# Products that nobody reads, issued on TensorE ahead of each stage and inside the joins of an eight-layer kernel

### Which function is being tuned?

```python
x = _layernorm(x + _L0_attn_ref(...))    # causal attention, 8 heads, gated
x = _layernorm(x + _L0_ffn_ref(...))     # 8 experts, top 2
x = _layernorm(x + _L1_attn_ref(...))    # full attention, 16 heads
x = _layernorm(x + _L1_ffn_ref(...))     # two layers of windowed attention and gated GELU
x = _layernorm(x + _L2_attn_ref(...))    # linear attention
x = _layernorm(x + _L2_ffn_ref(...))     # token mix
x = _layernorm(x + _L3_attn_ref(...))    # gated delta rule, 8 heads
x = _layernorm(x + _L3_ffn_ref(...))     # 32 experts, router
```

### What was edited?

A helper issues float32 products of the identity with the identity repeated four times (128 x 512 results) into a PSUM bank that is free at that place. Their results are overwritten and no semaphore counts them. They are issued before TensorE's first wait in every stage, before the wait of each group in every join except the first, after the last group of the joins without `layernorm`, twice at each of the eight ramp positions of the two windowed attentions (ahead of the position's waits), and before one inner wait of the delta gates. In all that is some 245 products: 4 to 12 at the start of a stage, 13 in a plain join, 10 in the one without a norm of the residual, 16 in each `layernorm` join, 16 in each ramp.

```diff
@@ -75,6 +75,12 @@
         for s in self.spent:
             sp.sem_clear(s)
         self.spent = []
+
+
+def stay_busy(core, bank, count):
+
+    for _ in range(count):
+        core.nc.tensor.matmul(bank[:], core.identity[:], core.identity[:].unsqueeze(1).broadcast_to([P, T, P]))
 
 
 def join(core, name, load=False, add_branch=True, rms=None, scale=None, scale_plus=0.0, shift=False, layernorm=None,
@@ -347,12 +353,15 @@
                                      start=False, stop=True).then_inc(half_shifted, 1)
 
                 if layernorm:
+                    stay_busy(core, core.banks[0], 4)
                     pe.wait_ge(step_loaded, 16)
                     for g in range(2):
                         shift_half(g)
                 for g in range(B if to_chan else 0):
                     if layernorm and g + 2 < B:
                         shift_half(g + 2)
+                    if not load:
+                        stay_busy(core, core.banks[g], 3 if layernorm else 2 if g or not residual_norm else 5)
                     if own_operand:
                         pe.wait_ge(operand_ready, g + 1)
                         if layernorm:
@@ -363,6 +372,8 @@
                         tick = nc.tensor.transpose(core.banks[g][:, n * P:(n + 1) * P], operand[:, i, :],
                                                    core.identity[:])
                     tick.then_inc(transposed, 1)
+                if to_chan and not layernorm:
+                    stay_busy(core, core.banks[7], 2)
 
 
 def at_least(engine, semaphore, value):
@@ -495,6 +506,7 @@
 
             @block.tensor
             def _(pe):
+                stay_busy(core, free_bank, 4)
                 if gates:
                     pe.wait_ge(constants_loaded, n_constants)
                     for t in range(TILES):
@@ -765,6 +777,7 @@
 
             @block.tensor
             def _(pe):
+                stay_busy(core, gate_bank, 4)
                 pe.wait_ge(loaded, 32)
                 for t in range(TILES):
                     tick = nc.tensor.matmul(gate_bank[:, bass.ts(t, X)], core.xn_chan[:, bass.ts(t, P)], w_gate[:])
@@ -925,6 +938,7 @@
 
             @block.tensor
             def _(pe):
+                stay_busy(core, y_bank, 6)
                 pe.wait_ge(loaded, 16 * len(names))
                 for t in range(TILES):
                     tick = nc.tensor.matmul(y_bank[:, bass.ts(t, X)], core.xn_chan[:, bass.ts(t, P)], w_router[:])
@@ -1148,6 +1162,7 @@
                         tick = nc.tensor.matmul(out_bank[:, bass.ts(t, P)], attn_t[:, t, :], w_out[:])
                     tick.then_inc(out_ready, 1)
 
+                stay_busy(core, t_bank, 6)
                 pe.wait_ge(first_loaded, 16 * FIRST)
                 pe.wait_ge(constants_ready, 2)
                 project(0)
@@ -1341,6 +1356,7 @@
 
             @block.tensor
             def _(pe):
+                stay_busy(core, v_banks[0], 4)
                 pe.wait_ge(loaded, 16 * len(loads))
                 with pe.Fori(0, B // PLACES) as turn:
                     for u in range(PLACES):
@@ -1636,6 +1652,8 @@
                     tick.then_inc(pv_ready, 1)
 
                 def position(b, n, end):
+                    if n < 0:
+                        stay_busy(core, pv_bank, 2)
                     if n == 0:
                         pe.wait_ge(loaded, 16 * (len(loads) - 1))
                         pe.wait_ge(mask_ready, 1)
@@ -1667,6 +1685,7 @@
                                                     start=(pair == 0), stop=(pair == PAIRS - 1))
                         tick.then_inc(out_ready, 1)
 
+                stay_busy(core, pv_bank, 12)
                 pe.wait_ge(w_loaded, 16)
                 run(pe, position)
 
@@ -1823,6 +1842,7 @@
 
             @block.tensor
             def _(pe):
+                stay_busy(core, y_banks[0], 4)
                 pe.wait_ge(loaded, 16 * len(loads))
                 give_credit(pe, y_ready)
                 with pe.Fori(0, B // 2) as turn:
@@ -1943,10 +1963,12 @@
 
             @block.tensor
             def _(pe):
+                stay_busy(core, core.banks[0], 4)
                 pe.wait_ge(loaded, 48)
                 for t in range(TILES):
                     tick = nc.tensor.matmul(core.banks[0][:, bass.ts(t, 2 * H)], core.xn_chan[:, bass.ts(t, P)], w_ab[:])
                 tick.then_inc(ab_ready, 1)
+                stay_busy(core, core.banks[1], 8)
                 pe.wait_ge(decay_ready, 1)
                 nc.tensor.transpose(core.banks[1][:, 0:P], gate[:].rearrange("p h t -> p (h t)"), core.identity[:]
                                     ).then_inc(row_ready, 1)
@@ -2323,6 +2345,7 @@
                     if mid: result(mid, 1)
                     if new: measure(new, 2)
 
+                stay_busy(core, k_bank, 8)
                 pe.wait_ge(constants_ready, 3)
                 windows(pe, window)
```

### What does the profiler show before the change?

The page is one execution under the profiler, slowest core; times in us unless marked ns, Lnnn a source line. Parts: engine busy times, 40 slices in busy tenths (PEclk is TensorE's granted clock), DMA queues, the critical chain, the costliest instruction groups (busy, mean ns, idle before and its releaser), DMA issues. The chain is left out here.

```text
span 2821.6 us, 46128 instructions
## 1 busy us (share of the span) xinstructions
PE 2413.4 (86%) x15017; PEld 1634.1 (58%) x15017; DVE 1637.6 (58%) x3353; ACT 1206.5 (43%) x3255; POOL 704.4 (25%) x640
## 2 busy tenths in 40 slices
PE   6997996999999968997699865459999999999676
PEld 3554664455555534554356534348888888888544
DVE  2555444555555557774477645546767666666523
ACT  4553222655555535553355324224444444444212
POOL 1001001000000027761577421123332223323100
PEclk9998997999999978998699976579999999999868
DMA  0000000000000000000000000010000000000000
GB/s 25 5 4 1 23 22 4 5 4 4 4 4 4 4 26 1 0 0 10 27 1 0 3 9 16 4 42 35 32 5 34 34 1 34 34 34 1 0 18 15
DMA packets 22682, 37.16 MB, mean 13 GB/s; under 512 B 5632, under 2 KB 15904, under 8 KB 20544
## 3 DMA queue, kind: packets, MB, share of 16 engines
q1 hardware_dynamic: 22592, 36.06, 3.9%
HBM read 34.61 MB, written 1.18 MB: 13 GB/s over the span
## 5 line engine op out<-in xcount | busy, mean ns | idle before, releaser
L696 DVE TENSOR_REDUCE full_neg_max<-psum 128x2 f32<-128x1024 f32 x128 | 156.8, 1225 | 96.6 <-PE psum L531 95.7
L2358 ACT COPY delta_defect<-psum 128x512 f32<-128x512 f32 x160 | 93.8, 586 | 263.5 <-PE psum L2225 263.3
L2225 PE MATMUL psum<-delta_system,delta_inverse 128*128 128x128 f32 x1280 | 176.1, 280 | 16.4 <-DVE delta_inverse L2495 12.9
L2236 PE MATMUL psum<-delta_inverse,delta_defect 128*128 128x128 f32 x1280 | 174.1, 279 | 16.5 <-ACT delta_defect L2358 16.5
L2236 PEld LDWEIGHTS psum<-delta_inverse,delta_defect 128*128 128x128 f32 x1280 | 157.7, 191 | 38.7 <-ACT delta_defect L2358 36.6
L651 ACT ACTIVATE full_probs<-psum,full_neg_max 128x512 f32<-128x512 f32 x256 | 174.4, 691 | 2.4 <-DVE full_neg_max L696 2.4
L2225 PEld LDWEIGHTS psum<-delta_system,delta_inverse 128*128 128x128 f32 x1280 | 155.3, 191 | 30.1 <-DVE delta_inverse L2495 29.7
L2495 DVE SCALAR_TENSOR_TENSOR delta_inverse<-delta_inverse,psum 128x512 f32<-128x512 f32 x160 | 109.1, 682 | 109.6 <-PE psum L2236 109.6
L2453 DVE SCALAR_TENSOR_TENSOR delta_kq<-psum,delta_w_conv,delta_kq 128x511 f32<-128x511 f32 (+2 forms) x192 | 142.9, 745 | 41.7 <-ACT delta_kq L2335 40.5
L545 PEld LDWEIGHTS psum<-identity,full_probs 128*128 128x128 f32 x1024 | 112.1, 140 | 94.9 <-issue 89.3
L701 DVE COPY full_probs_t<-psum 128x512 f32<-128x512 f32 x128 | 88.5, 692 | 129.1 <-PE psum L545 129.1
(11 more groups left out here) (386 smaller groups left out, 5717.0 us busy)
## 6 DMA issues: line engine op xcount, KB each, us to landing
delta_product<-decay_rows SPq DMA_DIRECT2D x8, 1024.0 KB, 5.5
delta_decay<-decay_rows SPq DMA_DIRECT2D x8, 1024.0 KB, 7.5
experts_w<-in_w_experts SPq DMA_DIRECT2D x8, 384.0 KB, 3.1
full_w_land<-in_w_attn SPq DMA_DIRECT2D x8, 256.0 KB, 2.6
delta_w_in<-in_w_in SPq DMA_DIRECT2D x8, 256.0 KB, 2.5
local_w_qkv<-in_w_qkv_local SPq DMA_DIRECT2D x2, 768.0 KB, 4.5
x_tok<-in_tokens SPq DMA_DIRECT2D x4, 256.0 KB, 2.8
causal_w_land<-in_w_attn SPq DMA_DIRECT2D x4, 256.0 KB, 2.6
```

The lines of the kernel that those rows point to most:

```text
L696: nc.vector.tensor_reduce(neg_max[:, s % STEPS, :], score_banks[s % 2][:, :, 0:width(s)], AX_X, ALU.max, negate=True).then_inc(max_ready, 1)
L2225: tick = nc.tensor.matmul(defect_bank[:, bass.ts(t, P)], x[:, t, :], w[:, t, :])
L2236: tick = nc.tensor.matmul(r_bank[:, bass.ts(t, P)], defect[:, t, :], x[:, t, :])
```

### What were the times without the change?

| what | value |
| --- | --- |
| time, median of 3 | 2823.99 us |
| profiled execution: time, span | 2823.35 us, 2821.6 us |
| mean granted TensorE clock | 0.920 |
| TensorE busy | 2413.4 us (86%) |
| VectorE busy | 1637.6 us (58%) |
| ScalarE busy | 1206.5 us (43%) |
| GpSimd busy | 704.4 us (25%) |

### What happened to the run time?

The kernel needs nearly the same time, 0.37% more.

The changed kernel takes 2831.57 us (median of six runs, 2829.87 to 2836.4) against 2822.49 us of the kernel before (six runs): a ratio of 1.0037, 95% interval 1.0025 to 1.0049. It is about 9 us slower, although the mean granted clock of TensorE rose from 0.920 to 0.965. From the page of the kernel after: the span, the busy time of the engines, and the digit rows of TensorE's busy share and granted clock.

A forecast was written before the change was run, and what follows sets the result against it. TensorE sets the pace mid-stage at full clock and at stage starts at half clock, VectorE and GpSimd in joins. Savings of 38 - 6 - 14 = 18 us plus 5 make 23 us: 2801 us, 8 times in 10 between 2776 and 2828.

The forecast's parts named there:

- 38 us saved at stage starts: Some eleven stage starts with 6 to 10 us of half-clock TensorE work: 3 to 4 us saved each, about 38 us.
- 6 us and 14 us lost in the windowed attentions and the joins: Two windowed attentions: GpSimd's first rotation about 3 us later, 6 us together; nine joins: 1 to 2 us each, about 14.
- 5 us saved inside them: Ramps and joins: some low-clock work inside them gets faster too, perhaps 5 us.
- The mechanism: Stage starts: added products hold the clock up; each microsecond with TensorE the limit at half clock gives back about 0.46.
- Both reasons given: Nine joins: last groups come faster than two products and the transposes need, and two more products trail; 1 to 2 us each.
- The strongest way to the other side: Joins' products do not hold the clock, twelve take some 20 us per windowed attention: about 2850 us; slower by over 0.2%: 0.15.

### Why was the prediction wrong?

The forecast was 2801 us, faster by some 23 us, from 38 us saved at stage starts, 6 us and 14 us lost in the windowed attentions and the joins, and 5 us saved inside them. The kernel got slower by 9 us, to 2831.57 us. Of the some 32 us between the two, 23.6 lie in the first of these terms and 5.1 in that of the joins.

**The main cause.** The added products of the joins make the joins longer, and the clock that they keep up gives little back anywhere: in some joins they delay the transposes, in others they hold up the barrier behind the last copy. The eleven joins grew by 19.1 us and the two windowed attentions by 3.7 us, while the nine other stages gave back 14.4 us in all. With the joins' products taken out and all others kept, the joins were back at their old length and the time was 2818.11 us, 0.9995 of the kernel before; with the joins' products alone it was 2842.76 us, 1.0080 of it, and the nine other stages gained only 2.2 us. With those of the stage starts alone, outside the windowed attentions, and the code placed well, it was 2806.58 us, 0.9943 of it.

**The step that failed: 3 to 4 us at each of eleven stage starts, 38 us.** The mechanism was right, its size was not: the nine stages outside the windowed attentions and the delta rule gave 14.4 us together, 1.6 us each, and with only the stage starts' products kept and the code placed well 16.2 us. The estimate took all work up to the return of the full clock as work that the added products would bring to full clock. They do so only for the first piece. Before, the first three projections of the full attention took 2.08, 2.07 and 2.08 us and the scores 3.78 us; after (timeline of the changed kernel):

```profile
487.14 3.67 PE L83 MATMUL psum<-identity 128*128 128x512 f32 x8 [0.33 <-PEq L67]
491.72 1.12 PE L528 MATMUL psum<-xn_chan,full_w_now 128*128 128x512 f32 x2 [0.91 <-ACT full_w_now L641]
493.53 1.63 PE L528 MATMUL psum<-xn_chan,full_w_now 128*128 128x512 f32 x2 [0.69 <-ACT full_q_chan L631]
495.83 2.08 PE L531 MATMUL psum<-full_w_now,xn_chan 128*128 128x128 f32 x8 [0.68 <-ACT full_k_chan L633]
498.58 3.78 PE L543 MATMUL psum<-full_k_chan,full_q_chan 64*128 64x512 f32 x8 [0.68 <-ACT full_v_tok L635]
```

Two projections gained 0.96 and 0.44 us; the third and the scores ran at half clock as before. Here the real work goes through one bank and waits 0.7 us for ScalarE between two products. In the layer of eight experts the clock fell in another way, inside 4.2 us of gate products of 8 columns that follow each other without a gap (stretches of 1 us of the changed kernel; busy time of PE, PEld, DVE, ACT, POOL, then the granted clock, DMA share, GB/s):

```profile
288.00:289.00 1.00, 1.00 (x11) 1.00 (x10) 0.00 (x0) 0.00 (x0) 0.00 (x0) 1.00 0.13 18
289.00:290.00 1.00, 1.00 (x8) 1.00 (x7) 0.00 (x0) 0.00 (x0) 0.00 (x0) 0.61 0.62 184
```

So waits between the real pieces are not the only thing behind which it falls, and whether they make it fall in the full attention was not tried. In the second windowed attention, where two products of 512 columns stood at every ramp position, the clock was 1.00 in each of the first eight stretches of 5 us; without them and the twelve ahead it was 0.50 in the ramp. There the added work between the real pieces probably kept it. The Trainium skill, "TensorE: Matmul & The Clock Gate", Part 1, section "What's actually happening", says that "the default state is throttled, and activity releases the throttle"; the traces agree in the join ahead of the eight experts, where from 270 to 275 us the granted clock was 0.50 with TensorE busy for 1.50 of 5 us before, and 1.00 with it busy for all 5 us after.

**The joins, forecast at 14 us lost, lost 19.1 us.** The forecast counted nine joins at 1 to 2 us each, those with two products behind the last group; they lost 16.0 us, 1.8 us each. The two joins with `layernorm` had no term and lost 3.1 us. Both reasons given are in the trace, in different joins. Between the two windowed layers groups came 1.67 us apart and a pair took 1.88 us at full clock and 3.48 us partly at half: the last copy came 3.5 us later and the join grew by 4.0 us. In the join ahead of the eight experts the last copy ended 14.36 us into it before and 14.40 us after, and the join still grew by 1.1 us, since the next stage began 0.26 us behind the trailing pair instead of 0.25 us behind the copy. In the first join, where nothing but this pair was added, it took 3.07 us and the join grew by 2.15 us. In sum the last copies came 9.9 us later and 9.2 us were lost behind them. In the join ahead of the first windowed attention ScalarE's last copy ends 0.2 us behind the pair, and nothing was lost. That leaving out the trailing pairs alone would give back the 9.2 us is inferred from these rows; no run tried it.

**The windowed attentions, forecast near zero (6 us lost, some of 5 us gained), lost 3.7 us.** Twelve added products ahead of the first projection were expected to push it back by 4 us; in the first of the two stages it slipped by 5.8 us, since two products of the first ramp position stand ahead of it too, and GpSimd's first rotation slipped by 4.4 us where 3 were forecast. Each stage grew by only 1.8 us. With the added products of these two stages taken out and all others kept, the second of them ran from its 5th to its 30th us at half clock, and the two were 1.6 us shorter than before, which is within what stages move from kernel to kernel. So all these products together buy nothing that can be read. GpSimd, busy for 4.6 to 4.7 of 5 us in the second half of that time, probably sets the pace there; the ramp's products were not tried without the twelve.

**The strongest way to the other side** was that the joins' products do not hold the clock, with 2850 us. The sign was right and the reason wrong: they hold it (1.00 in the join where it was 0.50, 1.00 at the start of the windowed attention), fourteen added products took 12.25 us ahead of the first windowed attention, where some 20 us were feared for twelve, and the kernel is slower because holding it was dearer than it was worth.

**What was not counted at all** is where the code lies. It played no part in the changed kernel (the delta stage is 0.8 us longer), but with the stage starts' products alone the kernel took 2851.39 us, with 41.9 us lost in the delta stage, and that would have hidden their gain. With eight products of 8 columns more ahead of the loop it took 2806.58 us.

### What carries over to other kernels?

Products that only hold TensorE's clock can be worth it (0.9943 here) where TensorE surely waits for something else anyway, as for weights at a stage start; between groups of a pipeline whose interval is near theirs they turn a waiting engine into the limit, and ahead of a barrier they delay all engines, even when every real operation is in time. A gain in granted clock is no gain in time: count the real work at half clock that sits on the path, and how much of it comes right behind the added products, before adding any. When an edit changes the length of an engine's code ahead of a large loop, compare that loop's turns and the packets of the instruction queue before judging the edit.

### What did the runs show of the hardware that was not expected?

The delta stage's loop of seven turns was fetched anew in five or six of them, or in none, by its place in TensorE's code. The delta stage took 821.9 us in the kernel before and 822.7 us after the change; with 56 added products, 50 of them ahead of its loop, 863.8 us; with the same 56 and eight narrow ones more ahead of the loop 824.0 us; with the 56 made narrow, 8 columns instead of 512, 873.6 us. A long turn took about 106 us instead of 97.6 and brought nine packets of 16 KB with one stop of 5.4 to 6.0 us on TensorE, behind which the clock was at half for some microseconds (a granted clock of 0.61 and 0.70 in the two stretches of 5 us from 2040 us, in the kernel with 863.8 us). The two kernels with the long turns, five and six of them, moved 90 and 99 packets in the instruction queue, the others 45 to 48. Behind the first of these kernels' numbers stands one profiled execution of 2845.96 us; two of its four runs took 2857 us.

The Trainium skill, "Runtime: NRT & Kernel Launch", section "Instruction fetch mechanics", states that TensorE keeps 128 KiB of instructions as a queue refilled in blocks of 16 KiB, and that a taken branch whose target is not in the current window of two pages has to wait for a fetch. The traces agree in the size of a packet (1.47 MB in 90 packets, 16.3 KB each) and in the stop at the turn of the loop. They differ in the window: in the kernel before no packet of the instruction queues arrived from 2048 to 2648 us, over six turns of this loop, though a turn that is fetched anew brings nine blocks. As an estimate from the page's 128 KiB, nine blocks (144 KiB) would be more than TensorE holds, which would explain why a shift by eight products decides; that the loop spans one block less in the fast cases is an inference from that figure and was not seen in a run.
